# A first attention whose softmax is divided after the weighing, with its sums formed on TensorE

## The chip, the cores and the metric

The kernel runs on one core of one Trainium2 chip. The metric is device time in microseconds for one execution; 627.18 us is the median of three runs (626.81 to 630.37) of the kernel before. One execution was also profiled.

## The reference

64 sequences of 32 rows and 128 channels pass through an attention with a conditioning row ("the image"), a delta-rule block, a second local attention and a routed feed-forward with 8 experts. The change touches only the first attention:

```python
qkv = word_hidden_states @ c_attn_w + c_attn_b
q_word, k_word, v_word = jnp.split(qkv, 3, axis=-1)
k_img = img @ uk_w.T + uk_b
v_img = img @ uv_w.T + uv_b
k = jnp.concatenate([k_img, k_word], axis=1)
v = jnp.concatenate([v_img, v_word], axis=1)
scores = jnp.einsum('bhqd,bhkd->bhqk', q, k) / jnp.sqrt(jnp.float32(HDIM))
scores = jnp.where(causal[None, None], scores, jnp.float32(MASK_OUT))
scores = scores + mask
attn = jax.nn.softmax(scores, axis=-1)
out = jnp.einsum('bhqk,bhkd->bhqd', attn, v)
out = out.transpose(0, 2, 1, 3).reshape(B, S, EMBED)
out = out @ c_proj_w + c_proj_b
```

There are 16 heads of 8 channels. Every query sees one image key and 32 word keys, so a softmax row has 33 entries. Its result feeds the delta-rule block (convolutions, Gram matrices, a triangular inverse by forward substitution, filters, gates).

## The kernel before

Every engine has its own instruction queue, written out by hand in program order; semaphores (names in `wait_ge` and `then_inc`) tie them together. The first attention walks over T = 16 tiles of 128 rows (four sequences each) in a software pipeline with a function `tile1(t)` on each engine:

- TensorE (PE), L576: `project(t-3)`, `scores(t)`, `turn(t-2)`, `v_rows(t)`, `weigh(t-2)`, then `pieces`.
- VectorE (DVE), L1158: pieces that come before, `mask1(t)`, `values1(t)`, `norm1(t-1)`, `q_out` at t = 6 and 8, then pieces that come after.
- ScalarE (ACT), L901: `projected(t-3)`, `softexp(t-1)`, pieces, `turned(t-2)`, `weighed(t-2)`, `k_masked` at t = 6 and 8, last pieces.
- GpSimd (POOL), L383: `shift(t)`, which subtracts the row maximum.

`scores` (L517) makes 16 products of 32x32 weights with 132 columns, as two groups of two head groups each; between the groups PE waits for its own first group (`a_sg`), since both write the same banks. `mask1` (L1128) scales, masks and takes the maximum. `softexp` (L876) is the exponential over 528 columns. `norm1` (L1146) sums 33 columns per head, takes 16 reciprocals per row, multiplies 512 columns (the image column apart), and spreads the image weight over four sequences (`Pie1`). `turn` (L547) transposes the normalised weights and the image weights on PE; `turned` copies both out of PSUM (L886, L889). `weigh` (L557) makes 16 products of 128x32 weights by 32 columns into bank 5, `weighed` copies them to `aT1` (L895). `project` (L568) adds two products in bank 4: the image's value, already projected (`Z1`, made once by `image_projected` with `cproj`), and `cproj` by `aT1`. `projected` (L899) writes `hT`.

For t below 6 a piece that prepares image values for one of the two attentions follows each tile on PE and ACT (L493, L502, L512, L1063, L1069, L1075). From t = 8 on pieces of the first half of the delta-rule block are laid between the tiles. Half 0 projects k, q and v from `hT` (L620), ACT scales them (`taps`, L924), DVE runs a four-tap convolution (L1181, three instructions for each piece of 512 columns); DVE has k0 at t = 9, q0 and v0 at t = 10, k1 and q1 at t = 11, v1 at t = 12, ahead of `mask1` of that tile. On ACT the `taps` stand behind `softexp(t-1)`. Gates (L626), the Gram product, `sums`, `readings`, `short` and `long` follow on PE at t = 11 to 16 (L635, L650 to L653). On DVE `invert` (L1238, L1240) eliminates rows: 1 to 4 behind tile 14, 5 to 15 behind tile 15, and 16 on behind the loop. The loop there is:

```python
            for t in range(T + 1):
                if t == 9:
                    dve.wait_ge(s_wb, 16)
                tile1(t, LAST.get(t, ()), FIRST.get(t, ()))
            invert(0, 16, 24)
            scaled(0)
            invert(0, 24, 31)
```

PE's and ACT's loops run to T + 3. The second attention and the second half of the delta-rule block start on PE at L688 when DVE has written the last convolution of half 1 and the residual.

## Time and profile before

| what | value |
|---|---|
| median of three runs | 627.18 us |
| the profiled execution's own time | 628.77 us |
| its span | 625.9 us |
| PE busy | 424.9 us (68%), 8196 matmuls |
| DVE busy | 411.7 us (66%), 962 instructions |
| ACT busy | 270.9 us (43%), 646 instructions |
| POOL busy | 134.7 us (22%), 136 instructions |
| chain that ended last | PE 35%, DVE 33%, issue 13%, ACT 8%, POOL 7%, DMA 3% |

The first attention fills the span from 15.4 us to about 169 us. Busy shares are averages over all of it; what a stage is worth has to be read from its rows. In the timeline a row merges neighbouring instructions of one line; PEld is the weight load. fp32 products take two PE instructions each, transposes one.

### The profile page before, as it was taken

What the parts mean: (1) busy time and instruction counts of PE and PEld (TensorE: products, weight loads), DVE (VectorE), ACT (ScalarE), POOL (GpSimd) and SP (SyncE); (2) the same over time, 40 slices, a digit from 0 to 9 for tenths busy, and PEclk for the clock granted to TensorE, in tenths of its full rate; (3) what the DMA queues carried; (4) which work ended last, traced back from release to release, by engine and by line L of the source; (5) the groups of instructions that cost most, each with busy time, mean ns of one, the idle gap of its engine ahead of it and who ended that gap; (6) DMA issues with size and microseconds to landing.
All of it is one profiled execution on the core that took longest, in us unless ns stands there. A gap on an engine that the chain in (4) does not pass through costs nothing.

```text
span 625.9 us, 18738 instructions
## 1 busy us (share of the span) xinstructions
PE 424.9 (68%) x8196; PEld 328.0 (52%) x8196; DVE 411.7 (66%) x962; ACT 270.9 (43%) x646; POOL 134.7 (22%) x136
## 2 busy tenths in 40 slices
PE   5988786887770075985876865478788875239950
PEld 2765454545540052765766864267677765227730
DVE  0667688589999942578588887837746661614535
ACT  4345437543252345761543655176536542003410
POOL 3311101100100002012012211103222555632560
PEclk9889888796575568887886898599969996559985
DMA  9973000000000000000000000070000000111216
GB/s 293 249 176 70 2 2 1 3 3 5 3 3 1 0 1 2 2 2 6 2 3 2 4 3 1 1 269 3 2 1 3 28 18 27 43 55 41 57 36 201
DMA packets 26536, 25.39 MB, mean 41 GB/s; under 512 B 3920, under 2 KB 22576, under 8 KB 26264
## 3 DMA queue, kind: packets, MB, share of 16 engines
q1 hardware_dynamic: 24664, 20.83, 12.2%
q0 software_dynamic: 1792, 3.38, 1.7%
q8 instruction: 64, 1.05, 0.7%
q14 instruction: 16, 0.13, 0.1%
HBM read 14.61 MB, written 9.59 MB: 39 GB/s over the span
## 4 chain that ended last, share of the span: by engine, by line
PE 35%; DVE 33%; issue 13%; ACT 8%; POOL 7%; DMA 3%; SPq 0%; POOLq 0%; DVEq 0%; ACTq 0%
PE PS L688 5%; POOL xscr L423 4%; DVE AR L1181 3%; PE PS L734 3%; DVE AR L1240 3%; PE PS L827 3%; DVE AR L1238 2%; ACT AR L993 2%; PE PS L543 2%; PE PS L635 2%; PE PS L834 2%; PE PS L726 2%; DVE AR L1295 2%; PE PS L716 1%; DVE AR L1338 1%
## 5 line engine op out<-in xcount | busy, mean ns | idle before, releaser
L688 PE MATMUL PS<-XT,W 128*128 128x128 f32 x512 | 79.3, 316 | 10.7 <-ACT AR L993 7.2
L993 ACT ACTIVATE AR<-PS,W 128x128 f32<-128x128 f32 x256 | 71.5, 374 | 33.4 <-PE PS L688 33.0
L688 PEld LDWEIGHTS PS<-XT,W 128*128 128x128 f32 x512 | 73.5, 226 | 16.8 <-ACT AR L993 10.4
L400 POOL TENSOR_TENSOR AR<-AR,SM 128x544 f32<-128x544 f32 x16 | 18.9, 1183 | 214.6 <-DVE SM L1349 214.6
L409 POOL TENSOR_TENSOR AR<-AR,Cn 128x512 f32<-128x512 f32 x32 | 32.9, 1048 | 69.7 <-DVE AR L1365 69.7
L1338 DVE COPY AR<-AR 64x512 f32<-64x512 f32 x64 | 27.2, 426 | 27.7 <-ACT AR L993 26.9
L380 POOL TENSOR_TENSOR AR<-AR,SM 128x528 f32<-128x528 f32 x16 | 17.1, 1072 | 112.9 <-DVE SM L1137 112.9
L635 PE MATMUL PS<-AR 32*32 32x32 f32 x2048 | 24.3, 205 | 24.3 <-issue 24.3
L635 PEld LDWEIGHTS PS<-AR 32*32 32x32 f32 x2048 | 22.0, 116 | 29.5 <-issue 29.3
L734 PE MATMUL PS<-AR,W 128*128 128x128 f32 x256 | 37.3, 306 | 0.0
L1110 ACT ACTIVATE AR<-PS,W 128x308 f32<-128x308 f32 x32 | 16.6, 518 | 47.9 <-PE PS L827 47.9
L734 PEld LDWEIGHTS PS<-AR,W 128*128 128x128 f32 x256 | 34.2, 215 | 2.2 <-issue 0.7
L423 POOL DMA_INDIRECT xscr<-AR,SM x32 | 31.4, 981 | 15.0 <-issue 8.3
L709 PE MATMUL PS<-AR 64*64 64x64 f32 x1024 | 22.8, 241 | 16.9 <-DVE SM L1369 7.3
L1181 DVE SCALAR_TENSOR_TENSOR AR<-PS,W,AR 128x496 f32<-128x496 f32 (+2 forms) x36 | 25.5, 714 | 8.7 <-ACT AR L924 7.8
L680 PE MATMUL PS<-AR,W 128*128 128x512 f32 x8 | 7.6, 1101 | 34.6 <-DVE AR L1317 34.6
L709 PEld LDWEIGHTS PS<-AR 64*64 64x64 f32 x1024 | 20.1, 152 | 20.6 <-issue 18.5
L462 POOL DMA_INDIRECT yscr<-AR,SM x24 | 22.8, 951 | 31.9 <-DVE AR L1553 26.2
L726 PE MATMUL PS<-AR 128*32 128x68 f32 x1024 | 20.2, 228 | 8.8 <-DVE AR L1338 7.9
L1369 DVE TENSOR_TENSOR SM<-PS,W 128x8 f32<-128x8 f32 x16 | 2.6, 163 | 34.8 <-ACT AR L1023 34.8
L1015 ACT ACTIVATE AR<-PS 128x512 f32<-128x512 f32 x32 | 17.4, 598 | 17.3 <-PE PS L709 17.2
L1240 DVE TENSOR_TENSOR AR<-AR 128x30 f32<-128x30 f32 (+14 forms) x60 | 23.1, 385 | 2.1
(237 smaller groups left out, 990.9 us busy)
## 6 DMA issues: line engine op xcount, KB each, us to landing
AR<-fc SPq DMA_DIRECT2D x2, 2048.0 KB, 11.3
W<-w SPq DMA_DIRECT2D x1, 3702.5 KB, 14.7
xscr<-AR SPq DMA_DIRECT2D x1, 2451.0 KB, 21.6
yscr<-AR SPq DMA_DIRECT2D x8, 256.0 KB, 4.5
AR<-yscr SPq DMA_DIRECT2D x8, 256.0 KB, 4.6
AR<-xscr SPq DMA_DIRECT2D x16, 64.5 KB
XT<-xT SPq DMA_DIRECT2D x4, 256.0 KB, 9.0
out<-AR SPq DMA_DIRECT2D x4, 256.0 KB, 2.3
```

Of the source, the lines that this page charges most:

```text
L409: pool.tensor_tensor(PTd[:, h], PTc.rearrange("p (h o q) -> p h o q", h=H3, o=1)[:, h].broadcast_to([P, H3 // 2, 2, L]), cs("jm2").rearran ...
L423: pool.indirect_dma_start(out=xscr, out_offset=bass.IndirectOffsetOnAxis(ap=sI[:, s * T + t:s * T + t + 1], axis=0), in_=Y[:, t, :], in_of ...
L462: pool.indirect_dma_start(out=yscr, out_offset=bass.IndirectOffsetOnAxis(ap=gI[0:b - a, 3 * e + s:3 * e + s + 1], axis=0), in_=YO[0:b - a, ...
L635: ins = mm(PS[o, b, 32 * i:32 * i + 32], lhs[o, 16 * c + i, :], rhs[o, 16 * c + i, :], start=True, stop=True)
L688: ins = mm(PS[:, c // 4, (c % 4) * P:(c % 4 + 1) * P], wt(name, c * P, (c + 1) * P), x, start=True, stop=True)
L709: ins = mm(PS[o:o + 64, 4 + f, (h // 2) * 64:(h // 2 + 1) * 64], kt3[64 * f:64 * f + 64, 64 * h:64 * h + 64], PTd[64 * f:64 * f + 64, h].r ...
L726: ins = mm(PS[32 * j:32 * j + 32, 2 + c // 4, (c % 4) * 68:(c % 4 + 1) * 68], qs[:, c, 32 * j:32 * j + 32], kx3[:, c, j].rearrange("p h k ...
L734: ins = mm(bank(4, P), wt("wo3", c * P, (c + 1) * P), aT3[:, c, :], start=False, stop=(c == C3 - 1))
L993: ins = A(dst[:, c, :], PS[:, c // 4, (c % 4) * P:(c % 4 + 1) * P], ACT.Identity, bias=wt(bias, c, c + 1))
L1181: ins = dve.scalar_tensor_tensor(out=y[:, :, s:L], in0=x[:, :, 0:L - s], scalar=wt("cw" + name, 3 - s, 4 - s), in1=y[:, :, s:L], op0=ALU.m ...
L1240: link(dve.tensor_tensor(X[:, j + 1:L, 0:j], X[:, j + 1:L, 0:j], u, ALU.add))
L1338: ins = dve.tensor_copy(kx3[o, c, :, f, 1:L + 1], kpl[o, c].rearrange("p c (j n) -> p c j n", j=J))
```

## The change

Four things change together. The exponentials are no longer normalised before the transposes: ACT writes the 512 word columns (`P1`) and, in an instruction of its own, the 16 image columns (`pi1`). The sums over the keys are formed on PE in the layout of the weighed values, next to them in bank 5: one product with the constant `hi` and four with `hmv`. The image's value is weighed into the same accumulation (`Z1`, now made with the identity in place of `cproj`), so `project` has one product. And DVE takes the reciprocal of 128 columns of sums and multiplies (`divided1`) where ACT copied (`weighed`). PE's `scores` is split, with `project(t-3)` between its two groups; DVE's loop gets one more pass, t = 17.

```diff
--- before.py
+++ after.py
@@ -50,7 +50,7 @@
 EPS = 1e-9
 
 CONSTS = [("ident", P), ("hmE", P), ("ones", P), ("before", P), ("hm4", G1), ("hmv", P), ("hm16", H1),
-          ("jm4", J), ("c01", K1), ("nonc", K1), ("lowm", L * L), ("keepT", L), ("band", K3), ("jm2", 2),
+          ("hi", P), ("jm4", J), ("c01", K1), ("nonc", K1), ("lowm", L * L), ("keepT", L), ("band", K3), ("jm2", 2),
           ("rank", E), ("ebase", 2 * E), ("wbase", E), ("dummy", 2 * T), ("tok", T), ("empty", SCOLS), ("slotix", 3)]
 WEIGHTS = [("wqkv", 3 * D), ("cproj", D), ("ukT", D), ("uvT", D), ("condT", NB),
            ("bq1", 1), ("bk1", 1), ("ukb", 1), ("uvb", 1), ("cpb", 1), ("bv1", 1),
@@ -127,8 +127,8 @@
         qf = ar(0, N)
         Kx = ar(N, 2 * 16 * 4 * K1).rearrange("p (r b h k) -> p r b h k", r=2, b=16, h=4)
         S2 = ar(6272, 1056).rearrange("p (r h k) -> p r h k", r=2, h=H1)
-        P1 = ar(7328, 1056).rearrange("p (r h k) -> p r h k", r=2, h=H1)
-        Pn1 = ar(8384, 512)
+        P1 = ar(7328, 1024).rearrange("p (r n) -> p r n", r=2)
+        rT1 = ar(8384, P)
         PT1 = ar(8896, 1024).rearrange("p (r g n) -> p r g n", r=2, g=G1)
         Vx1 = ar(9920, 1536).rearrange("p (r j c) -> p r j c", r=3, j=J)
         Z1 = AR[0:64, 11456:13504].rearrange("p (t c) -> p t c", t=T)
@@ -140,8 +140,7 @@
         ubv = small(1)
         cpb2 = small(1)
         mx1 = small(2 * H1).rearrange("p (r h) -> p r h", r=2)
-        sm1 = small(H1)
-        rs1 = small(H1)
+        pi1 = small(2 * H1).rearrange("p (r h) -> p r h", r=2)
 
         vie = br(0, 1024).rearrange("p (b h) -> p b h", h=H1)
         Z2s = AR[0:64, AREA_A + 1024:AREA_A + 3072].rearrange("p (h c) -> p h c", h=H3)
@@ -227,7 +226,7 @@
         s_vie, s_z1p, s_z1 = sem("vie"), sem("z1_ps"), sem("z1_sb")
         s_ak, s_ak3, s_z2p, s_z2s, s_z2d, s_z2 = sem("ak_ps"), sem("ak_sb"), sem("z2_ps"), sem("z2_sb"), sem("z2_dram"), sem("z2_in")
         s_mk = sem("mask_sum")
-        a_sg, a_s, a_s1, a_mx, a_s3, a_p, a_pn = (sem(f"a_{n}") for n in ("sg", "s", "s1", "mx", "s3", "p", "pn"))
+        a_sg, a_s, a_s1, a_mx, a_s3, a_p, a_pi = (sem(f"a_{n}") for n in ("sg", "s", "s1", "mx", "s3", "p", "pi"))
         a_pie, a_t, a_pt, a_v, a_vx, a_pv, a_at, a_h, a_hs = (
             sem(f"a_{n}") for n in ("pie", "t", "pt", "v", "vx", "pv", "at", "h", "hs"))
         ch_v, ch_p = sem("dve_chain"), sem("pool_chain")
@@ -490,7 +489,7 @@
                 for t in range(8 * r, 8 * r + 8):
                     if t % 4 == 0 and t >= 8:
                         pe.wait_ge(s_z1, t // 4 - 1)
-                    ins = mm(PS[0:64, 6 + (t // 4) % 2, (t % 4) * P:(t % 4 + 1) * P], vie[:, J * t:J * t + J, :], wt("cproj"), start=True, stop=True)
+                    ins = mm(PS[0:64, 6 + (t // 4) % 2, (t % 4) * P:(t % 4 + 1) * P], vie[:, J * t:J * t + J, :], ident, start=True, stop=True)
                     if t % 4 == 3:
                         ins.then_inc(s_z1p, 1)
 
@@ -514,25 +513,27 @@
                 ins.then_inc(s_z2p, 1)
 
 
-            def scores(t):
-                if t % 4 == 0:
-                    pe.wait_ge(s_qsw, t // 4 + 1)
-                    pe.wait_ge(s_ksw, t + 4)
-                    pe.wait_ge(s_k00, t // 4 + 1)
-                if t == 0:
-                    pe.wait_ge(s_imgsb, 3)
-                else:
-                    pe.wait_ge(a_s1, 2 * t)
-                for g in (0, 2, 1, 3):
-                    if g % 2:
+            def scores(t, part):
+                if part == 0:
+                    if t % 4 == 0:
+                        pe.wait_ge(s_qsw, t // 4 + 1)
+                        pe.wait_ge(s_ksw, t + 4)
+                        pe.wait_ge(s_k00, t // 4 + 1)
+                    if t == 0:
+                        pe.wait_ge(s_imgsb, 3)
+                    else:
+                        pe.wait_ge(a_s1, 2 * t)
+                for g in (part, 2 + part):
+                    if part:
                         pe.wait_ge(a_sg, 2 * t + g // 2 + 1)
                     for j in range(J):
-                        o, at = slice(32 * g, 32 * g + 32), 132 * (g % 2)
+                        o, at = slice(32 * g, 32 * g + 32), 132 * part
                         ins = mm(PS[32 * j:32 * j + 32, g // 2, at:at + 132], qf[o, t * P + 32 * j:t * P + 32 * j + 32],
                                  Kx[o, (t // 4) % 2, 4 * (t % 4) + j].rearrange("p h k -> p (h k)"), start=True, stop=True)
-                    if g % 2 == 0:
+                    if part == 0:
                         ins.then_inc(a_sg, 1)
-                ins.then_inc(a_s, 1)
+                if part:
+                    ins.then_inc(a_s, 1)
 
             def v_rows(t):
                 pe.wait_ge(s_x[t // 4], 16)
@@ -545,33 +546,35 @@
                 ins.then_inc(a_v, 1)
 
             def turn(t):
-                pe.wait_ge(a_pn, t + 1)
+                pe.wait_ge(a_p, t + 1)
                 pe.wait_ge(a_pie, t + 1)
                 if t >= 1:
                     pe.wait_ge(a_pt, 2 * t)
                     pe.wait_ge(a_hs, t)
                 for g in range(G1):
-                    pe.transpose(PS[:, 2, g * P:(g + 1) * P], Pn1[:, g * P:(g + 1) * P], ident)
+                    pe.transpose(PS[:, 2, g * P:(g + 1) * P], P1[:, t % 2, g * P:(g + 1) * P], ident)
                 pe.transpose(PS[0:64, 4, 0:P], Pie1[:, t % 2].rearrange("p j h -> p (j h)"), ident).then_inc(a_t, 1)
 
             def weigh(t):
-                pe.wait_ge(a_pt, 2 * t + 1)
+                pe.wait_ge(a_pt, 2 * t + 2)
                 pe.wait_ge(a_vx, t + 1)
                 if t >= 1:
                     pe.wait_ge(a_at, t)
+                mm(PS[:, 5, 0:P], Z1[:, t, :], PiT1[0:64, t % 2], start=True, stop=False)
                 for j in range(J):
                     for g in range(G1):
-                        ins = mm(PS[32 * g:32 * g + 32, 5, 32 * j:32 * j + 32], Vx1[:, t % 3, j, 32 * g:32 * g + 32],
-                                 PT1[:, t % 2, g, 32 * j:32 * j + 32], start=True, stop=True)
+                        mm(PS[32 * g:32 * g + 32, 5, 32 * j:32 * j + 32], Vx1[:, t % 3, j, 32 * g:32 * g + 32],
+                           PT1[:, t % 2, g, 32 * j:32 * j + 32], start=False, stop=(j == J - 1))
+                mm(PS[:, 5, P:2 * P], cs("hi")[0:64], PiT1[0:64, t % 2], start=True, stop=False)
+                for g in range(G1):
+                    ins = mm(PS[32 * g:32 * g + 32, 5, P:2 * P], cs("hmv", 0, 32), PT1[:, t % 2, g], start=False, stop=True)
                 ins.then_inc(a_pv, 1)
 
             def project(t):
                 pe.wait_ge(a_at, t + 1)
-                pe.wait_ge(a_pt, 2 * t + 2)
                 if t >= 1:
                     pe.wait_ge(a_hs, t)
-                mm(PS[:, 4, P:2 * P], Z1[:, t, :], PiT1[0:64, t % 2], start=True, stop=False)
-                mm(PS[:, 4, P:2 * P], wt("cproj"), aT1[:, t % 2], start=False, stop=True).then_inc(a_h, 1)
+                mm(PS[:, 4, P:2 * P], wt("cproj"), aT1[:, t % 2], start=True, stop=True).then_inc(a_h, 1)
 
             def tile1(t, pieces=()):
                 if t < T:
@@ -584,10 +587,12 @@
                             pe.wait_ge(s_ksw, 12)
                         q_proj(t // 2 - 1)
                         k_proj(t // 2 - 1)
+                if t < T:
+                    scores(t, 0)
                 if 3 <= t < T + 3:
                     project(t - 3)
                 if t < T:
-                    scores(t)
+                    scores(t, 1)
                 if 2 <= t < T + 2:
                     turn(t - 2)
                 if t < T:
@@ -876,23 +881,18 @@
             def softexp(t):
                 act.wait_ge(a_s3, t + 1)
                 if t >= 2:
+                    act.wait_ge(a_t, t - 1)
+                A(P1[:, t % 2].rearrange("p (h k) -> p h k", h=H1), S2[:, t % 2, :, 1:K1], ACT.Exp).then_inc(a_p, 1)
+                if t >= 2:
                     act.wait_ge(a_pie, t - 1)
-                A(P1[:, t % 2].rearrange("p h k -> p (h k)"), S2[:, t % 2].rearrange("p h k -> p (h k)"), ACT.Exp).then_inc(a_p, 1)
+                A(pi1[:, t % 2], S2[:, t % 2, :, 0], ACT.Exp).then_inc(a_pi, 1)
 
             def turned(t):
                 act.wait_ge(a_t, t + 1)
                 if t >= 2:
                     act.wait_ge(a_pv, t - 1)
                 A(PT1[:, t % 2].rearrange("p g n -> p (g n)"), bank(2), ACT.Copy).then_inc(a_pt, 1)
-                if t >= 2:
-                    act.wait_ge(a_h, t - 1)
                 A(PiT1[0:64, t % 2], PS[0:64, 4, 0:P], ACT.Copy).then_inc(a_pt, 1)
-
-            def weighed(t):
-                act.wait_ge(a_pv, t + 1)
-                if t >= 2:
-                    act.wait_ge(a_h, t - 1)
-                A(aT1[:, t % 2], bank(5, P), ACT.Copy).then_inc(a_at, 1)
 
             def projected(t):
                 act.wait_ge(a_h, t + 1)
@@ -907,7 +907,6 @@
                     piece(0)
                 if 2 <= t < T + 2:
                     turned(t - 2)
-                    weighed(t - 2)
                 if t in (6, 8):
                     k_masked(t // 2 - 1)
                 for piece in last:
@@ -1143,17 +1142,19 @@
                 dve.tensor_tensor(Vx1[:, t % 3], PS[:, 3, :].rearrange("p (j c) -> p j c", j=J),
                                   cs("hmv").rearrange("p (o c) -> p o c", o=1).broadcast_to([P, J, P]), ALU.mult).then_inc(a_vx, 1)
 
-            def norm1(t):
-                dve.wait_ge(a_p, t + 1)
-                link(dve.tensor_reduce(sm1, P1[:, t % 2], AX.X, ALU.add))
-                link(dve.reciprocal(rs1, sm1))
-                if t >= 1:
-                    dve.wait_ge(a_t, t)
-                dve.tensor_tensor(Pn1.rearrange("p (h k) -> p h k", h=H1), P1[:, t % 2, :, 1:K1],
-                                  rs1.rearrange("p (h o) -> p h o", o=1).broadcast_to([P, H1, L]), ALU.mult).then_inc(a_pn, 1)
-                link(dve.tensor_tensor(sm1, P1[:, t % 2, :, 0], rs1, ALU.mult))
-                dve.tensor_tensor(Pie1[:, t % 2], sm1.rearrange("p (o h) -> p o h", o=1).broadcast_to([P, J, H1]),
+            def image1(t):
+                dve.wait_ge(a_pi, t + 1)
+                if t >= 2:
+                    dve.wait_ge(a_t, t - 1)
+                dve.tensor_tensor(Pie1[:, t % 2], pi1[:, t % 2].rearrange("p (o h) -> p o h", o=1).broadcast_to([P, J, H1]),
                                   cs("jm4").rearrange("p (j o) -> p j o", o=1).broadcast_to([P, J, H1]), ALU.mult).then_inc(a_pie, 1)
+
+            def divided1(t):
+                dve.wait_ge(a_pv, t + 1)
+                link(dve.reciprocal(rT1, bank(5, P, P)))
+                if t >= 2:
+                    dve.wait_ge(a_h, t - 1)
+                dve.tensor_tensor(aT1[:, t % 2], bank(5, P), rT1, ALU.mult).then_inc(a_at, 1)
 
             def tile1(t, pieces=(), before=()):
 
@@ -1163,7 +1164,9 @@
                     mask1(t)
                     values1(t)
                 if 1 <= t <= T:
-                    norm1(t - 1)
+                    image1(t - 1)
+                if 2 <= t < T + 2:
+                    divided1(t - 2)
                 if t in (6, 8):
                     q_out(t // 2 - 1)
                 for piece in pieces:
@@ -1396,7 +1399,7 @@
             FIRST = {9: (lambda h: convolve(h, ("k", 0)),), 10: (lambda h: convolve(h, ("q", 0), ("v", 0)),), 11: (lambda h: convolve(h, ("k", 1), ("q", 1)),),
                      12: (lambda h: convolve(h, ("v", 1)),), 13: (gram_turned,), 14: (sums_turned,)}
             LAST = {13: (v_turned, lambda h: stats(h, 2)), 14: (scale_system, mask_system, readings_out, lambda h: invert(h, 1, 5)), 15: (lambda h: invert(h, 5, 16),)}
-            for t in range(T + 1):
+            for t in range(T + 2):
                 if t == 9:
                     dve.wait_ge(s_wb, 16)
                 tile1(t, LAST.get(t, ()), FIRST.get(t, ()))
@@ -1586,6 +1589,7 @@
     c["hm4"] = (p[:, None] % 32) // D1 == np.arange(4)[None]
     c["hmv"] = (p[:, None] // L == (p[None] % 32) // D1)
     c["hm16"] = p[:, None] // D1 == np.arange(H1)[None]
+    c["hi"] = (p[:, None] < 4 * H1) & (p[:, None] % H1 == p[None] // D1)
     c["jm4"] = j[:, None] == np.arange(J)[None]
     c["c01"] = np.arange(K1)[None] <= q[:, None] + 1
     c["nonc"] = -10000.0 * (1 - c["c01"])
```

## Rows read from the trace of the kernel before

**Rows 1.** Who DVE waited for, from 158 to 226 us (total, times, longest)
```profile
DVE SM L1315 <- ACT SM L986: 0.6, 1, 0.6
```

**Rows 2.** Windows: us, then busy time (count) of PE, PEld, DVE, ACT, POOL; clock; DMA
```profile
78.50:86.30 7.80, 7.74 (x113) 4.97 (x109) 6.71 (x13) 1.98 (x7) 1.07 (x1) 0.69 0.01 2
...
143.60:166.00 22.40, 16.80 (x637) 13.87 (x631) 20.72 (x58) 6.73 (x15) 1.07 (x1) 0.58 0.02 4
166.00:224.00 58.00, 21.01 (x565) 12.10 (x564) 55.38 (x93) 21.77 (x34) 2.13 (x2) 0.56 0.00 1
```

**Rows 3.** Timeline, tiles 16 and 17: start, duration, line, idle before and releaser
```profile
161.23 0.40 DVE L1238 TENSOR_TENSOR AR<-AR 128x240 f32<-128x240 f32 x1
...
166.82 0.65 PE L564 MATMUL PS<-AR 128*32 128x32 f32 x32 [0.69 <-ACT AR L886]
```

**Rows 4.** Timeline, DVE: first and last instruction of one norm1
```profile
25.98 0.69 DVE L1148 TENSOR_REDUCE SM<-AR 128x16 f32<-128x528 f32 x1
...
27.82 0.23 DVE L1155 TENSOR_TENSOR AR<-SM,Cn 128x64 f32<-128x64 f32 x1
```

**Rows 5.** Groups of instructions by shape: DVE's reciprocals and a multiply reading PSUM
```profile
L1149 DVE RECIPROCAL SM<-SM 128x16 f32<-128x16 f32 x16 | 4.1, 254 | 0.5
...
L1225 DVE RECIPROCAL SM<-SM 128x32 f32<-128x32 f32 x2 | 0.7, 344 | 0.0
...
L1492 DVE TENSOR_TENSOR SM<-SM,PS 128x128 f32<-128x128 f32 x1 | 0.3, 273 | 0.0
```

**Rows 6.** Timeline, PE and ACT in tile 8, TensorE at full clock
```profile
67.42 0.48 PE L573 MATMUL PS<-AR 64*128 64x128 f32 x2
...
67.83 0.49 PE L574 MATMUL PS<-AR,W 128*128 128x128 f32 x2
68.25 0.18 PEld L531 LDWEIGHTS PS<-AR 32*32 32x32 f32 x16
...
68.77 0.24 PEld L531 LDWEIGHTS PS<-AR 32*32 32x32 f32 x16 [0.34 <-PE PS L531]
69.22 0.42 PEld L554 LDWEIGHTS PS<-Cn,AR 128*128 128x128 f32 x4 [0.20 <-issue]
...
69.91 0.81 PEld L543 LDWEIGHTS PS<-W,XT 128*32 128x32 f32 x32 [0.20 <-issue]
...
70.52 0.26 ACT L889 ACTIVATE AR<-PS 64x128 f32<-64x128 f32 x1
70.70 0.47 PEld L564 LDWEIGHTS PS<-AR 128*32 128x32 f32 x32
```

**Rows 7.** Timeline, PE in tile 16, at half clock
```profile
152.40 0.79 PE L573 MATMUL PS<-AR 64*128 64x128 f32 x2
153.12 0.79 PE L574 MATMUL PS<-AR,W 128*128 128x128 f32 x2
```

**Rows 8.** Timeline, PE: waits in tiles 2 and 3, ahead of 6 and behind 8
```profile
28.19 0.63 PE L554 MATMUL PS<-Cn,AR 128*128 128x128 f32 x4 [1.17 <-DVE AR L1155]
...
34.41 0.63 PE L554 MATMUL PS<-Cn,AR 128*128 128x128 f32 x4 [0.45 <-ACT hT L899]
...
52.76 1.13 PE L472 MATMUL PS<-XT,W 128*128 128x512 f32 x2 [1.17 <-ACT AR L1075]
...
74.90 1.13 PE L620 MATMUL PS<-hT,W 128*128 128x512 f32 x2 [3.61 <-DVE AR L1126]
```

**Rows 9.** Timeline, tiles 10 to 12: from project to the convolutions
```profile
84.96 0.49 PE L574 MATMUL PS<-AR,W 128*128 128x128 f32 x2
...
85.49 0.37 ACT L899 ACTIVATE hT<-PS,SM 128x128 f32<-128x128 f32 x1 [3.03 <-PE PS L574]
...
87.00 4.35 DVE L1181 SCALAR_TENSOR_TENSOR AR<-PS,W,AR 128x496 f32<-128x496 f32 x6 [1.29 <-ACT AR L924]
...
96.00 4.35 DVE L1181 SCALAR_TENSOR_TENSOR AR<-PS,W,AR 128x496 f32<-128x496 f32 x6
...
107.69 2.22 DVE L1181 SCALAR_TENSOR_TENSOR AR<-PS,W,AR 128x496 f32<-128x496 f32 x3 [2.61 <-ACT AR L924]
```

## The prediction

> **What bounds the kernel now.** The views were read in this order: the chain of waits, to see where this attention's tiles lie on it; the list of who DVE waited for; the busy time by stage; then the timeline tile by tile. Busy shares of the whole span mislead: PE and DVE are both near two thirds busy. The stages differ. From 166 to 224 us DVE is busy for 55.38 of 58 us while PE has 21.01 [rows 2], and between 158 and 226 us it waits for anybody once, for 0.6 us [rows 1]. What DVE starts at 161.23, `invert` from row 16 on [rows 3], therefore sets the end of half 0, and with it PE's start of the next phase; I find no slack behind it, so every us by which that instruction moves goes to the end. Before that, from 15 to about 157 us, PE, ACT and DVE hand one tile around, and the bound changes from tile to tile.
>
> **What DVE gains.** Of each `norm1` all but its last instruction goes: 27.82 - 25.98 = 1.84 us [rows 4]. In its place stands the divide. No row has a reciprocal of 128 columns. Sixteen columns take 254 ns and 32 take 344, 5.6 ns a column [rows 5]; 344 + 96 x 5.6 = 0.88 us, some 0.02 more for a PSUM source. The low end is that of a multiply, 0.27 us [rows 5]; the high end, four times the 32-column row, is 1.38. I take 0.92, since the two rows differ by that slope. With the multiply (0.27) and the wait between the two (0.04 as between dependent instructions, an estimate from starts 0.29 apart for 0.254 of work) the divide is 1.23 us. DVE's own work falls by 1.84 - 1.23 = 0.6 us a tile, 10 us in 16 tiles. This would be the gain if DVE's work were the only bound; what follows is why it isn't. The Trainium skill, "VectorE: DVE Perf Modes", section "First, the fixed hardware budget", says that a reciprocal is an iterated divide repeated eight times. At its 0.96 GHz that would be 8.3 ns a column, 1.07 us for 128, an estimate by that page, and 0.15 more for each divide than I take; the rows, with 5.6, bear out the iteration and not the full price.
>
> **What PE pays.** At full clock a two-instruction product of 64x128 or 128x128 weights, alone between other shapes, takes 0.41 us (67.83 - 67.42, and 68.25 - 67.83) [rows 6]. `weigh` gets two of them (the image's value and `hi`): 0.82. The four `hmv` products are 8 instructions of the shape of `v_rows`, whose 32 take 70.70 - 69.91 = 0.79: 0.20. Its start now also waits for the second copy, which ends at 70.78 where the weights load at 70.70: about 0.13. Together 1.15. At half clock a product takes 0.72 [rows 7], and `weigh` gets 1.84. Both ends: 0.5 and 1.5 at full clock, if the products pipeline (half the 0.41) or drain at each change of shape. Given back: `project` loses one product, 0.41, and the remaining one fills part of the 0.34 us in which PE waits inside `scores` (68.77) [rows 6]. Project and scores now take 69.22 - 67.42 = 1.80; they will take 0.20 + 0.41 + 0.45 = 1.06, a gain of 0.7 (1.0 at half clock). Net +0.4 a tile at full and +0.8 at half clock. Where the transposes wait for ACT's `hT`, the 0.7 is hidden and the whole 1.15 is paid. The products of `Z1` only change their moving operand: nothing. ACT's copy `weighed` (0.28) goes and a 16-column exponential of about 0.2 comes: nothing, except in the loop below. POOL and the DMA queues get nothing.
>
> **Adding it up along the order.** (1) At t = 2 the first transposes no longer wait for `norm1`, 1.17 us [rows 8], which pays the first `weigh`. At t = 3 and 4 the transposes wait for `hT`, as at 34.41 [rows 8], which ACT's image copies hold up, and at t = 5 the divide comes too late to gain, so next to nothing is given back: about 1.0 + 1.4 (part at half clock) + 1.0, so the projections of tile 6 (52.76 [rows 8]) come 3.4 us later. In tiles 6 to 8 0.7 comes back three times against three dearer weighings, partly under the wait of 3.61 us for `q_out` on DVE [rows 8]; with the divide ahead of `q_out` k0's projection (74.90) is late by 2.1.
> (2) Tile 9 lies at a granted clock of 0.69, so mostly at the 1.2 GHz level, and PE is busy for 7.74 of 7.80 us [rows 2]: +0.9. The convolution at 87.00 [rows 9] moves by 3.0.
> (3) A new loop. `project(t-3)` waits for the divide, the last thing DVE does in pass t-1; behind it on ACT, in queue order, stand `projected`, `softexp` and `taps`, and DVE's next convolution waits for those. Before, ACT's copy had long fed `project`. From the product's start to the convolution is 87.00 - 84.96 = 2.04 [rows 9], with the second exponential 0.2 more and 0.05 for the semaphore: 2.3. So the 9.00 us from convolution to convolution (96.00 - 87.00), in which DVE had no wait, become 9.00 - 1.84 + 1.23 + 2.3 = 10.7 to 10.8: the next one is late by 4.8. The one at 107.69 had 2.61 us of slack in ACT's queue [rows 9] and is late by 5.4; PE's gates and Gram products follow it.
> (4) Tiles 13 to 17 are PE's: +0.3, +0.5, then at half clock (0.58 from 143.6 [rows 2]) +0.8, +1.3, +1.3, the last two without `scores` to shorten. `weigh(15)`, which ends at 166.82 + 0.65 = 167.47 [rows 3], ends at 167.5 + 5.4 + 4.2 = 177.1.
> (5) **A new wait at the head of DVE's queue.** Pass 17 holds `divided1(15)`, and behind it stands all of `invert` from row 16. DVE got there at 161.23; it now waits for `weigh(15)` and divides: 177.1 + 0.1 + 1.23 = 178.5. Even if nothing else moved it would be 168.8, 7.6 us late. The 10 us saved earlier only make this wait longer.
>
> The sum is 178.5 - 161.2 = +17.3 us on a span of 625.9; on the profiled execution's own 628.77 that is 646.1, and since that execution was 1.6 above the median of the runs, 627.18 + 17.3 = **644 us**.
>
> **Rivals.** (a) The wait at t = 17 alone: the loop of (3) is shorter than I think, or the products pipeline. For it: PE has issue gaps that could swallow 0.5 us a tile. Then +7.6 and 1 to 5 for the last slow tiles: 636 to 640 (chance 0.20). (b) Dearer: each change of array shape costs more than the rows' 0.41 holds, and the new idle time leaves TensorE at the low clock for longer. From rows: `weigh` changes shape three times more, at the 0.2 by which 0.41 exceeds two transposes of a stream, five of which take 69.91 - 0.20 - 69.22 = 0.49 [rows 6]: +0.6 on each of about 11 tiles, 6 to 7 us; and PE's clock was 0.56 where it had 21 of 58 us to do [rows 2]. 650 to 655 (0.14). The Trainium skill, "TensorEngine Tiling (Array Packing)", section "Key Properties", has it that a change of tiling mode drains the array; by that rule the sum would be 651. The 0.41 already holds such a drain, so I don't add it. (c) **Faster**: DVE's 0.6 us a tile and the earlier transposes shorten the whole front. It decides at `weigh(15)`: it has to end before 159.9 (161.23 less a divide) instead of 167.47, so PE's front would have to shrink by 7.6 us. If it shrank by the full 10, the end would be 2.5 us earlier plus what later passes save: 620 to 625. Against it: PE gets work in every tile, and tiles 15 to 17 hang on PE and ACT alone (0.03). (d) No change: the wait at t = 17 is there, but PE comes early enough to leave less than 6 us, 621 to 633 (0.05, near the lower bound of a). (e) The stall is taken up in the later stage: the rows of DVE from 166 on leave 2.6 us idle in all, so no; in (d).
>
> **How the numbers follow.** My case has 0.58, a 0.20, b 0.14, c 0.03, d 0.05. The range 634 to 652 goes from the low end of (a), with 2 us for a front that gives something back, to the middle of (b), and leaves out about 0.16. A time within 1% (620.9 to 633.5, about what a measurement of this kernel can tell from no change) has 0.06, faster 0.02, slower 0.92.
>
> **What would show it.** In the trace after: DVE idle for some 10 us ahead of the last reciprocal of 128 columns, released by PE's `weigh`, with `invert` of 240 columns right behind; reciprocals of 0.9 us; DVE idle ahead of the convolutions of tiles 10 and 11 by 2 us or more, released by ACT's taps; transposes never again waiting for DVE's normalisation; the span from `invert` to PE's next phase unchanged near 63 us. It is wrong if `weigh(15)` ends before 168, if the divide is under 0.8 or over 1.5 us, or if the stretch behind 224 us changes by more than 2 us.

## The result, and the profile after

The changed kernel takes 635.46 us (median of four runs, 632.62 to 638.20) beside 626.99 for the kernel before (624.96 to 630.37): a ratio of 1.0129, with an interval of 1.0079 to 1.0179. It is slower, as forecast, and inside the range, but by 8.5 us and not by 17.3. (The ratios in this document leave out runs over 1.5% above the fastest of the same kernel; so a ratio can lie lower than that of the medians beside it.)

I read both traces at four landmarks: the start of POOL's `shift` of tiles 8 and 15, PE's first product of the next phase (L693 after), and the end of the span. In us:

| | before | after | difference |
|---|---|---|---|
| up to `shift(8)` | 71.68 | 69.05 | -2.6 |
| `shift(8)` to `shift(15)` | 76.33 | 81.21 | +4.9 |
| `shift(15)` to the next phase | 76.98 | 86.33 | +9.4 |
| next phase to the end | 400.9 | 395.8 | -5.1 |
| span | 625.9 | 632.4 | +6.5 |

The spans of these two executions differ by 6.5 us, the medians by 8.5. The two middle rows are the forecast's mechanism; the first and the last are where it missed. First the mechanism. The timeline of the kernel after, around the head of DVE's queue at t = 17 (start, duration, engine and line, idle before and releaser):

```profile
162.46 0.29 DVE L1157 TENSOR_TENSOR AR<-PS,AR 128x128 f32<-128x128 f32 x1
...
170.22 0.79 PE L568 MATMUL PS<-AR,Cn 64*128 64x128 f32 x2
...
171.66 0.96 DVE L1154 RECIPROCAL AR<-PS 128x128 f32<-128x128 f32 x1 [8.91 <-PE PS L570]
172.66 0.29 DVE L1157 TENSOR_TENSOR AR<-PS,AR 128x128 f32<-128x128 f32 x1
172.87 0.40 DVE L1241 TENSOR_TENSOR AR<-AR 128x240 f32<-128x240 f32 x1
...
236.59 6.51 PE L693 MATMUL PS<-XT,W 128*128 128x128 f32 x32 [3.30 <-DVE AR L1184]
```

DVE has finished the divide of tile 14 at 162.75 and stands idle for 8.91 us until `weigh(15)` is done; `invert` from row 16, which has nothing to do with that tile, starts at 172.87 and not at 161.23 [rows 3]. The list of who DVE waited for from 160 to 232 us says the same: where [rows 1] had one wait of 0.6 us, there are now two.

```profile
DVE AR L1154 <- PE PS L570: 8.9, 1, 8.9
DVE SM L1318 <- ACT SM L985: 0.6, 1, 0.6
```

Busy time by stage, windows of the kernel after with the columns of [rows 2]: the row of tile 9, that from before the stall to its end, and that behind it.

```profile
77.32:86.32 9.00, 7.48 (x120) 4.50 (x119) 6.63 (x11) 2.37 (x7) 1.07 (x1) 0.88 0.00 0
149.28:171.70 22.42, 16.49 (x657) 12.64 (x656) 12.65 (x32) 5.16 (x12) 1.07 (x1) 0.65 0.02 4
171.70:236.59 64.89, 18.89 (x531) 11.27 (x531) 61.82 (x108) 21.08 (x31) 2.10 (x2) 0.58 0.00 1
```

In the 22 us before `invert` DVE is busy for 12.65 us, where it was for 20.72 of 22.40 [rows 2]. Behind it, 61.82 of 64.89 us are busy, and from `invert` of row 16 to PE's first product it is 172.87 to 236.59 = 63.72 us, as before (161.23 to 224.99 = 63.76).

The prices. PE's `weigh` in tile 2, at full clock, and DVE's divide behind it:

```profile
26.37 0.48 PE L563 MATMUL PS<-AR 64*128 64x128 f32 x2
26.79 0.46 PE L566 MATMUL PS<-AR 128*32 128x32 f32 x32
27.17 0.49 PE L568 MATMUL PS<-AR,Cn 64*128 64x128 f32 x2
27.59 0.42 PE L570 MATMUL PS<-AR,Cn 128*32 128x128 f32 x8
27.94 1.33 PE L501 MATMUL PS<-W 128*128 128x64 f32 x10
28.21 0.94 DVE L1154 RECIPROCAL AR<-PS 128x128 f32<-128x128 f32 x1
29.19 0.29 DVE L1157 TENSOR_TENSOR AR<-PS,AR 128x128 f32<-128x128 f32 x1
```

Start to start, the image's value costs 0.42, `hi` 0.42 and the four `hmv` 0.35: 1.19, against 1.02 before the wait for the copy (0.13), which isn't there in this tile. Most of the difference is in the four `hmv`, which I had at 0.20. The divide takes 29.48 - 28.21 = 1.27, and 172.87 - 171.66 = 1.21 at the stall. I had taken 1.23.

### The profile page after: what moved, and what is told of

Same layout as the page of the kernel before. It is cut to its first block, busy times and chain, and to the rows that moved or that the text cites. A ratio compares the mean times of both kernels' runs of the same rounds, so it can differ in the third digit from the quotient of the medians.

```text
span 632.4 us, 19023 instructions
## 1 busy us (share of the span) xinstructions
PE 426.3 (67%) x8356; PEld 325.8 (52%) x8356; DVE 409.4 (65%) x930; ACT 268.1 (42%) x646; POOL 134.4 (21%) x136
## 4 chain that ended last, share of the span: by engine, by line
PE 38%; DVE 30%; issue 13%; POOL 8%; ACT 7%; DMA 3%; SPq 0%; POOLq 0%; DVEq 0%; ACTq 0%
PE PS L693 5%; DVE AR L1184 4%; POOL xscr L422 4%; PE PS L640 4%; PE PS L739 3%; PE PS L832 3%; ACT AR L992 2%; PE PS L731 2%; PE PS L544 2%; DVE AR L1243 2%; PE PS L839 2%; DVE AR L1298 2%; DVE AR L1241 2%; PE PS L721 1%; PE PS L555 1%
## 5 line engine op out<-in xcount | busy, mean ns | idle before, releaser
L693 PE MATMUL PS<-XT,W 128*128 128x128 f32 x512 | 76.1, 306 | 12.6 <-ACT AR L992 7.8
L693 PEld LDWEIGHTS PS<-XT,W 128*128 128x128 f32 x512 | 70.1, 217 | 18.8 <-ACT AR L992 10.9
L640 PE MATMUL PS<-AR 32*32 32x32 f32 x2048 | 25.0, 210 | 26.4 <-issue 26.4
L640 PEld LDWEIGHTS PS<-AR 32*32 32x32 f32 x2048 | 23.0, 122 | 31.2 <-issue 30.9
L1184 DVE SCALAR_TENSOR_TENSOR AR<-PS,W,AR 128x496 f32<-128x496 f32 (+2 forms) x36 | 25.5, 715 | 14.5 <-ACT AR L923 13.7
L461 POOL DMA_INDIRECT yscr<-AR,SM x24 | 22.8, 950 | 31.1 <-DVE AR L1556 25.4
L899 ACT ACTIVATE hT<-PS,SM 128x128 f32<-128x128 f32 x16 | 6.0, 373 | 47.4 <-PE PS L577 47.3
L1349 DVE SCALAR_TENSOR_TENSOR AR<-PS,Cn 128x272 f32<-128x272 f32 x32 | 12.6, 436 | 18.4 <-PE PS L731 18.3
```

Of the source, the lines that this page charges most:

```text
L461: pool.indirect_dma_start(out=yscr, out_offset=bass.IndirectOffsetOnAxis(ap=gI[0:b - a, 3 * e + s:3 * e + s + 1], axis=0), in_=YO[0:b - a, ...
L640: ins = mm(PS[o, b, 32 * i:32 * i + 32], lhs[o, 16 * c + i, :], rhs[o, 16 * c + i, :], start=True, stop=True)
L693: ins = mm(PS[:, c // 4, (c % 4) * P:(c % 4 + 1) * P], wt(name, c * P, (c + 1) * P), x, start=True, stop=True)
L1184: ins = dve.scalar_tensor_tensor(out=y[:, :, s:L], in0=x[:, :, 0:L - s], scalar=wt("cw" + name, 3 - s, 4 - s), in1=y[:, :, s:L], op0=ALU.m ...
```

## The experiments

Thirteen runs followed, two of them repetitions of the two kernels. The theory: the change costs by two waits (at t = 17, and divide to project to taps in tiles 10 to 12) and by PE's 80 added products (five in each of 16 tiles, 160 instructions), and something behind the next phase gives 5 to 7 us back. The rival: the prices of `weigh` and divide were simply too high, and all the rest is chance from one execution to the next.

**Both kernels once more.**

> The kernel before, unchanged, for a second trace. Question: how much of what separates the two traces ahead of tile 9 (first scores 0.77 us earlier, image products at the high clock and not the low, an issue gap of 1.22 us gone: together some 3.5 us) and behind 236 us (5.1 us won back by code that did not change) is the draw of a run. If it is the draw, this trace differs from the first one by 1 to 5 us in the same places, with the time between the first L688 and the end between 395 and 401 us. If the new kernel causes it, this trace repeats the first within 0.5 us: 400.9 us from L688 to the end, the first POOL shift of tile 8 at 71.7 us.

> The changed kernel, unchanged, for a second trace. If the differences ahead of tile 9 and behind 236 us are draws, the stretch from the first L693 to the end comes out between 395 and 401 us again, not at 395.8. The wait ahead of the last divide should come back at 8.9 us plus or minus 1.5 in either case, since both sides of it are fixed by the order of the queues.

Before: 631.43 us, `shift(8)` at 71.41, the middle stretches 76.26 and 76.97, the last 404.7. After: 648.70 us, `shift(8)` at 82.72, the middle ones 79.70 and 86.70, the last 397.8. So the two middle rows of the table and the last repeat (+3.4, +9.7, -6.9), and the first does not: the same program is 13.7 us later at `shift(8)`. The wait ahead of the last divide came back at 9.2 us. The 404.7 is neither of the two things that I had expected of it, 400.9 again or 395 to 401. Windows from `shift(2)` to `shift(5)` (the clock is the third column from the end) of the kernel after,

```profile
27.13:47.74 20.61, 18.22 (x384) 13.49 (x374) 13.21 (x25) 9.52 (x33) 3.48 (x4) 1.00 0.83 174
```

of its repetition,

```profile
29.32:58.91 29.59, 27.27 (x367) 19.67 (x356) 13.00 (x24) 9.61 (x33) 3.48 (x4) 0.60 0.58 114
```

and of the kernel before:

```profile
30.28:50.96 20.68, 18.37 (x371) 14.49 (x373) 14.15 (x31) 10.30 (x34) 3.49 (x4) 0.92 0.66 143
```

The stretch runs between the same two landmarks of the work. In the two executions of the kernel after PE's work in it is the same but for 17 of 384 instructions at its end, and at a granted clock of 1.00, the 2.4 GHz level throughout, it takes 18.2 us; at 0.60, mostly the 1.2 GHz level, 27.3. The 9 us are the clock's. The profiled execution of the kernel after was a favourable draw.

**The last divide behind `invert`.**

```diff
-            for t in range(T + 2):
+            for t in range(T + 1):
...
             inverse_turned(0)
+            divided1(T - 1)
```

> One edit of the changed kernel: divided1(15) stands behind inverse_turned(0) on DVE and no longer ahead of invert from row 16. Theory (the wait at the head of DVE's queue is on the path): DVE's 8.9 us wait vanishes, PE's next phase starts 8 to 9 us earlier than in the changed kernel, and the time falls by as much, to 626 to 628 us, no more than 1 us above the kernel before. Rival (TensorE's dearer weighing sets the end; hT of tile 15 is late either way): PE's projections of half 1 start some 4 to 8 us later than now, the convolutions of half 1 wait for them, and the time stays within 2 us of the changed kernel's 635.5.

636.31 us beside 630.64, ratio 1.0055 [1.0017, 1.0093]; I had expected 626 to 628, and missed. `shift(15)` to the next phase took 81.44, 4.9 less than the 86.33 of the kernel after (I had 8 to 9) and 4.5 more than before. The divide still takes its 1.2 us; in place of the 8.9 us of idle time stand two new waits, 3.5 us together. DVE's list from 162 to 240 us has them, with the one of 0.6 us that was there already:

```profile
DVE AR L1272 <- PE PS L640: 1.9, 1, 1.9
DVE SM L1267 <- ACT AR L960: 1.6, 1, 1.6
DVE SM L1318 <- ACT SM L985: 0.6, 1, 0.6
```

The product of PE and the variances of ACT that these two wait for had been ready when DVE came late. So 4.9 of the 8.9 us came back, and most of the rest went to the next releasers.

**ACT's taps ahead of `projected` and `softexp`.** On the kernel after, on the kernel before, and with the late divide:

```diff
             def tile1(t, pieces=(), last=()):
+                for piece in pieces:
+                    piece(0)
                 if 3 <= t < T + 3:
...
-                for piece in pieces:
-                    piece(0)
```

> One edit of the changed kernel: on ACT the pieces of tiles 9 to 12 (the taps, whose projections PE has long made) stand ahead of projected(t-3) and softexp(t-1). Theory (the loop divide, project, projected, softexp, taps, convolution): DVE's waits of 2.2, 2.4 and 3.9 us ahead of the convolutions of tiles 10, 11 and 12 shrink below 0.5 us each, the convolution of tile 12 comes 6 to 8 us earlier; the wait at t = 17 stays, but weigh(15) comes 3 to 6 us earlier, and so does the end: 629 to 633 us. Rival (PE's projections k1, q1 and v1 or the gates bind there, not ACT's queue): the convolution of tile 12 moves by less than 2 us and the time by less than 1.5.

> The kernel before with the taps of tiles 9 to 12 ahead of projected and softexp on ACT. It tells whether the gain of that order belongs to the change's loop or was there before too. DVE waited 3.9, 1.29, 0 and 2.61 us ahead of the convolutions of tiles 9 to 12. Theory (the loop is the change's): from shift(8) to shift(12) 36 to 39 us instead of 40.5, and most of it is given back by DVE's longer wait for the Gram products; the time within 2 us of the kernel before. Rival (ACT's queue bound tiles 9 to 12 before as well): the time falls by 4 us or more.

> Both edits of the changed kernel at once: taps first on ACT, and divided1(15) behind inverse_turned(0) on DVE. If the two costs add up (theory): shift(8) to shift(15) about 76 us as with taps first alone, shift(15) to PE's next stage about 81.5 as with the late divide alone, in sum 9 to 10 us less than the changed kernel and 3 to 5 more than the kernel before, and the second stage still 4 to 7 shorter than in the kernel before: a time within 3 us of the kernel before, ratio 0.996 to 1.004. Rival (one wait in the place of the other: what tiles 9 to 12 gain comes back as a wait for PE's products of half 1): no more than 5 us less than the changed kernel, ratio above 1.005.

The loop of step (3) in the timeline of the kernel after, ahead of the convolution of tile 11:

```profile
93.99 0.94 DVE L1154 RECIPROCAL AR<-PS 128x128 f32<-128x128 f32 x1
...
95.31 0.67 PE L577 MATMUL PS<-AR,W 128*128 128x128 f32 x2 [2.91 <-DVE AR L1157]
96.01 0.37 ACT L899 ACTIVATE hT<-PS,SM 128x128 f32<-128x128 f32 x1 [8.51 <-PE PS L577]
...
97.63 4.36 DVE L1184 SCALAR_TENSOR_TENSOR AR<-PS,W,AR 128x496 f32<-128x496 f32 x6 [2.37 <-ACT AR L923]
```

Divide, product and `hT` each start as the one before ends, and exponential, taps (96.92) and convolution follow in ACT's order; DVE waits 2.37 us for it, and 5.21, 2.20 and 3.93 us at the other three. With the taps ahead the chain is cut: from `shift(8)` to `shift(12)` 35.74 us and not 45.90, but by `shift(15)` only 5 of the 10 us are left (76.29 against 81.21), since DVE then arrives early at what PE has not done yet. DVE's list in taps_first, `shift(8)` to `shift(15)`, in which the Gram product leads and not the convolution:

```profile
DVE AR L1199 <- PE PS L640: 6.6, 1, 6.6
DVE AR L1205 <- PE PS L658: 3.4, 1, 3.4
DVE AR L1184 <- ACT AR L923: 3.2, 2, 2.7
```

against this in the kernel after:

```profile
DVE AR L1184 <- ACT AR L923: 13.7, 4, 5.2
DVE AR L1199 <- PE PS L640: 4.1, 1, 4.1
DVE AR L1205 <- PE PS L658: 2.1, 1, 2.1
```

Times: taps_first 637.33, ratio 1.0129 [1.0049, 1.0208], with a clock of 0.73 in the front of its profiled execution; late_taps, both waits out, 629.23 beside 630.05, ratio 0.9956 [0.9919, 0.9993]; before_taps 628.28, ratio 0.9954 [0.9916, 0.9992]. For taps_first I had expected 629 to 633 and waits below 0.5 us ahead of the convolutions, and missed; the list still has one of 2.7. The same reorder is worth 1.8 us from `shift(8)` to `shift(15)` in the kernel before (74.54), which lacked the chain, and 5 after it. With the two waits taken out the change costs nothing that the time can show, and gains nothing beyond what the reorder gives the kernel before. That is a balance and not an absence of cost: in late_taps it is still 83.18 us from `shift(15)` to the next phase, 6.2 more than before, against 1.4 less from `shift(8)` to `shift(15)` and 397.3 us in the last stretch, 3.6 less than before.

**Without the division.** The kernel after with `divided1` left out (so nothing is divided by the sums), and ACT's copy of the weighed values back in its place:

```diff
+            def weighed(t):
+                act.wait_ge(a_pv, t + 1)
+                if t >= 2:
+                    act.wait_ge(a_h, t - 1)
+                A(aT1[:, t % 2], bank(5, P), ACT.Copy).then_inc(a_at, 1)
...
-                if 2 <= t < T + 2:
-                    divided1(t - 2)
...
-            for t in range(T + 2):
+            for t in range(T + 1):
```

> The changed kernel without its division: DVE does neither the reciprocal nor the multiply, ACT copies the undivided values as in the kernel before (weighed), DVE's loop has 17 passes. PE's dearer weighing and the split scores stay. Left out: the division, so the output isn't the reference's. Theory (DVE's divide makes the loop of tiles 10 to 12 and the wait at t = 17; PE's own work adds little): from POOL's shift of tile 8 to that of tile 15 it takes 72 to 76 us, against 76.3 before and 80 to 82 changed; from there to PE's next stage 74 to 76 us, against 77.0 before and 86.5 changed; time 3 to 9 us under the kernel before. Rival (PE's 0.4 to 0.8 us a tile are the larger part): the first stretch stays above 78 us, and the time is above the kernel before.

634.23 us, ratio 0.9963 [0.9913, 1.0013]. Behind tile 15 the stretch was 75.50, so the whole of the +9.4 hangs on the divide. From `shift(8)` to `shift(15)` it was 81.78 where the theory had 72 to 76: missed. The clock was 0.74 from `shift(8)` to `shift(10)` against 0.79 after, and 26.2 us passed there against 23.9; from `shift(10)` to `shift(12)` it was 18.4 against 22.0. The clock's draw may hide what was asked, but that is argued: the rival to this expectation had "above 78", and by this number it stands. The time, expected 3 to 9 us under the kernel before, isn't told from it. So the question was asked in another way.

**Whose stretch is it?** A copy in place of the reciprocal, whose result is then not a softmax, and the sums formed twice:

```diff
-                link(dve.reciprocal(rT1, bank(5, P, P)))
+                link(dve.tensor_copy(rT1, bank(5, P, P)))
```

```diff
-                mm(PS[:, 5, P:2 * P], cs("hi")[0:64], PiT1[0:64, t % 2], start=True, stop=False)
-                for g in range(G1):
-                    ins = mm(PS[32 * g:32 * g + 32, 5, P:2 * P], cs("hmv", 0, 32), PT1[:, t % 2, g], start=False, stop=True)
+                for again in range(2):
+                    mm(PS[:, 5, P:2 * P], cs("hi")[0:64], PiT1[0:64, t % 2], start=True, stop=False)
+                    for g in range(G1):
+                        ins = mm(PS[32 * g:32 * g + 32, 5, P:2 * P], cs("hmv", 0, 32), PT1[:, t % 2, g], start=False, stop=True)
```

> The changed kernel with the reciprocal of the sums replaced by a copy of them (so the softmax is not divided): the division costs VectorE about 0.3 us less 0.94, some 0.65 us less for each of 18 tiles. If VectorE's chain divide, project, taps, convolution carries tiles 8 to 15, that stretch gets 3 to 5 us shorter than 81.2; if TensorE does, it stays within 2 us. Behind tile 15, where VectorE waits for TensorE before the division of the last tile, the stretch to the next phase gets shorter by one division alone, 0.6 us of 86.3.

> The changed kernel with the two products that form the sums made twice for each tile. At the full clock they took 0.39 + 0.35 us. If TensorE carries tiles 8 to 15, the seven tiles there get 0.7 to 1.0 us longer each (from POOL's shift of tile 8 to that of tile 15, 81.2 becomes 86 to 88 us); if VectorE and its waits for ScalarE carry them, that stretch stays within 2 us of 81.2.

| us | after | copy_recip | double_sums |
|---|---|---|---|
| `shift(8)` to `shift(12)` | 45.90 | 42.74 | 45.20 |
| `shift(12)` to `shift(15)` | 35.31 | 35.73 | 40.17 |
| `shift(15)` to the next phase | 86.33 | 87.50 | 88.74 |

Neither of the two answers holds for the whole stretch, and both hold for a part: tiles 8 to 11 are carried by the loop over DVE (four reciprocals of 0.65 less, 3.2 us shorter at the same granted clock, 0.78; doubled sums show no cost, though at a clock of 0.83), tiles 12 to 14 by PE (the shorter divide gives nothing; the doubled sums cost 4.9, of which PE's busy time shows 35.06 - 30.43 = 4.6, at a clock of 0.86 against 0.85). Over both parts the copy gave 2.7 us, where I had 3 to 5 or less than 2, and the doubled sums 4.2, where I had 5 to 7 or less than 2. For the last stretch I expected 0.6 us less from the copy, and it got longer:

```profile
175.88 0.29 DVE L1154 COPY AR<-PS 128x128 f32<-128x128 f32 x1 [10.36 <-PE PS L570]
176.21 0.29 DVE L1157 TENSOR_TENSOR AR<-PS,AR 128x128 f32<-128x128 f32 x1
176.41 0.40 DVE L1241 TENSOR_TENSOR AR<-AR 128x240 f32<-128x240 f32 x1
```

The 0.65 is there from the copy's start to `invert` (0.53 against 1.21), and DVE's earlier savings only lengthened its wait for PE, from 8.91 to 10.36, while `weigh(15)` came 1.8 us later behind `shift(15)`. As times, single executions: 638.16 and 654.91 beside 632.04.

**Where the stretch behind the next phase's first product went.** No line of it differs between the kernels. In long runs of PE's 32x32 products (L635 before, L640 after) PE stops now and then, for 0.4 to 2.8 us, with nothing waited for that the list of semaphores shows ("issue"). To move only their place, products without a use were put where PE is idle in the kernel before, 80 in one kernel (160 instructions, as many as the change adds) and 40 in another:

```diff
             read_out(0)
+            for _ in range(80):
+                mm(PS[0:32, 5, 0:32], cs("ident")[0:32, 0:32], cs("ident")[0:32, 0:32], start=True, stop=True)
             out_proj(0)
```

> The kernel before with 80 small fp32 products (160 matmuls and their weight loads, the number that the change adds to PE's stream) put in behind read_out(0), where PE waits 27 us for DVE. Their results go to a free bank and nobody reads them. Theory (PE's issue gaps in the long runs of 32x32 products lie where its stream of instructions is refilled, and a stream longer by 320 instructions has fewer of them in the second stage): the stretch from PE's first product of the second stage to the end falls from 401 to 405 us (the two traces of the kernel before) to 394 to 398 (the four traces of changed kernels), and the time by 4 to 7 us, to a ratio of 0.989 to 0.994. Rival (the shorter second stage of the changed kernels comes from the clock's history or from data that arrive earlier or later): 401 to 405 us again, ratio within 0.998 to 1.002.

> The kernel before with 40 added matmuls and not 80. Theory (position of the stream): the gaps of the diagonal line lie at other instructions than in the kernel before and in the one with 80; their sum is between or differs from both, and the stretch from the first product of the next phase to the end is 391 to 405 us. Rival (the 80 products change something at the place where they stand, such as TensorE's clock there): 40 change half as much in the stretch of the first 20 us behind them, and the gaps behind lie where they lay in the kernel before.

> The kernel before with both small edits at once: 80 matmuls of 32 columns added in front of the output projection of the first row, and ScalarE's taps ahead of the eviction and exponential of its loop. Theory (issue gaps of TensorE's diagonal products lie by the position of its instruction stream, and the pad takes them out whatever happens ahead of it): the two gains are separate, 6.4 us and 1.8 us by the runs of each, so 620 to 625 us beside 630 and the stretch from TensorE's first product of the next phase to the end near 391 to 396 us. Rival (the gaps depend on when the engines meet and not on the count of instructions): with the taps moved that stretch is back at 400 to 407 us, and the time is 627 to 631.

> The changed kernel with the same 80 added matmuls of 32 columns in front of the output projection of the first row. Theory (the kernel before has a stream whose count puts TensorE's issue gaps badly, and the change's 160 added products had already moved them): the pad gains nothing here, the stretch from the first product of the next phase to the end stays within 3 us of the changed kernel's 396 to 398 us, and the time is the changed kernel's, 634 to 640 us beside 630, a ratio of 1.007 to 1.016. Rival (every added product behind the first attention helps, by count or by what it does to the clock): that stretch falls by another 6 us or more, to 391 or less, and the ratio to 1.000 to 1.006.

The last stretch, first product of the next phase to the end: 391.4 with 80, 396.5 with 40, 395.6 with 80 and the taps ahead, 398.0 with 80 on the kernel after. (I had expected 394 to 398 for the first, the others came as expected.) The same run of 128 products, 256 instructions, in the second stage follows as timelines of PE, whose last number counts instructions. In the kernel before:

```profile
243.88 1.27 PE L635 MATMUL PS<-AR 32*32 32x32 f32 x126
246.59 1.28 PE L635 MATMUL PS<-AR 32*32 32x32 f32 x128 [1.45 <-issue]
250.05 0.22 PE L635 MATMUL PS<-AR 32*32 32x32 f32 x2 [2.17 <-issue]
```

with the taps ahead (the same instructions on PE):

```profile
238.49 1.27 PE L635 MATMUL PS<-AR 32*32 32x32 f32 x126
241.72 1.93 PE L635 MATMUL PS<-AR 32*32 32x32 f32 x128 [1.97 <-issue]
245.72 0.26 PE L635 MATMUL PS<-AR 32*32 32x32 f32 x2 [2.07 <-issue]
```

with 40 added products:

```profile
241.13 2.29 PE L635 MATMUL PS<-AR 32*32 32x32 f32 x174
244.85 0.89 PE L635 MATMUL PS<-AR 32*32 32x32 f32 x82 [1.43 <-issue]
```

with 80:

```profile
240.51 2.17 PE L635 MATMUL PS<-AR 32*32 32x32 f32 x222
244.70 0.47 PE L635 MATMUL PS<-AR 32*32 32x32 f32 x34 [2.02 <-issue]
```

in the kernel after:

```profile
255.33 2.31 PE L640 MATMUL PS<-AR 32*32 32x32 f32 x223
259.52 0.69 PE L640 MATMUL PS<-AR 32*32 32x32 f32 x33 [1.89 <-issue]
```

and in the kernel after with 80 added:

```profile
258.66 1.83 PE L640 MATMUL PS<-AR 32*32 32x32 f32 x191
262.60 0.76 PE L640 MATMUL PS<-AR 32*32 32x32 f32 x65 [2.11 <-issue]
```

The break is behind the 126th instruction in all three traces with the stream of the kernel before, and again behind the 254th; it is behind the 222nd in both with 80 products added, behind the 223rd in all seven with after's stream, and behind the 191st in both kernels with 80 products more than that (after_pad and double_sums). It doesn't matter where in time the run lies (238 to 277 us). So the place is fixed by the count of instructions ahead of it. Ahead of the run stand 3498 matmul instructions of PE in the kernel before, 3578 with 40 products added, 3658 with 80 and in the kernel after, 3818 in after_pad. Counted from the start of the program, the breaks are then behind instruction 3624 and 3752, 3752, 3880, 3881 and 4009: 128 apart, give or take one. Added instructions don't push a break along; they change the work that falls on it. The kernel before has two breaks in this run, the others one: in those, the place 128 instructions earlier lies 46 to 95 instructions into the run, and no break of 0.4 us or more shows there.

What PE waits for at these places stands in the same traces, among the DMA queues of the two pages, before and after:

```profile
q8 instruction: 64, 1.05, 0.7%
```

```profile
q8 instruction: 66, 1.08, 0.7%
```

Each of these packets has 16384 bytes. 64 of them for 8196 matmul instructions and as many weight loads are one for every 256 instructions, which is 128 matmuls with their loads, the distance of the breaks. In the run above of the kernel before, two such packets end at 245.09 and 248.56 us, and PE goes on at 246.59 and 250.05, 1.50 and 1.49 us later. Inside the runs of this line the 15 traces have 223 breaks of 0.7 us or more; 208 of them end 1.2 to 1.6 us behind the end of such a packet, and the other 15 are one place of 0.73 us in each trace. So PE waits there for its own instructions: it is through with 128 of these in 1.28 us, and from one restart to the next it took 250.05 - 246.59 = 3.46.

Over the 191 us from the first product of the next phase the breaks of the line sum to 18.6, 22.8 and 24.0 us in the three traces with before's stream, and to 13.5 and 14.9 in the two of after. The whole last stretch takes 400.9 to 407.2 us in the three and 391.4 to 398.0 in the twelve with any other count. Up to the end of the line's last run the kernel before takes 130.7 us of it and the kernel after 127.0, so 3.7 of the 5.1 us are gained there. The granted clock doesn't sort the traces so: it is 0.823 to 0.825 over this stretch in the three and 0.824 to 0.840 in the twelve, and double_sums took 395.0 us at 0.824.

In time: before_pad 623.58 beside 630.05, ratio 0.9942 [0.9880, 1.0003], so not told from no change by the interval alone (I had 0.989 to 0.994); before_pad40 621.23 in one execution; pad_taps 625.87 beside 632.04, 0.9894 [0.9823, 0.9965]. In pad_taps the front drew a clock of 0.67 in its profiled execution, `shift(8)` at 72.78. after_pad took 640.19, ratio 1.0167 [1.0102, 1.0231], just above the 634 to 640 and 1.007 to 1.016 that I had expected: the pad, worth 9.5 us of trace in the kernel before, is worth nothing on the changed one, whose last stretch was 395.8 without it. That speaks against a gain with every added product. The sum of the breaks alone doesn't make the order of the lengths, though: after_pad has 19.2 us of them and 398.0. What a break costs may depend on who is waiting for that run; this isn't shown.

## Why the prediction was right or wrong

- **What sets the end of half 0: right.** `invert` from row 16 to the next phase kept its 63.7 us, so each us at that instruction reached the next phase.
- **Prices of divide and `weigh`: right** to 0.05 and 0.2 us. The reciprocal of 128 columns takes 0.94 to 0.96; the slope of [rows 5] gives 0.88, and I had taken 0.92. The estimate from the Trainium skill, "VectorE: DVE Perf Modes", "First, the fixed hardware budget", was 1.07; the trace lies between the two and nearer to the rows. The 651 us from the Trainium skill, "TensorEngine Tiling (Array Packing)", "Key Properties", is not borne out: the changes of shape cost what the 0.41 of [rows 6] already holds (0.42 start to start).
- **Step (1), the front: its size was wrong.** I had k0's projection late by 2.1 us; `shift(8)` came 2.6 us earlier in the profiled execution, and 2.9, 5.2, 5.7 and 11.0 us later than before's 71.68 in late_divide, taps_first, late_taps and after_again. The granted clock from `shift(2)` to `shift(5)` goes with it (1.00, then 0.86, 0.73, 0.74 and 0.60; copy_recip, no_divide and double_sums were 2.5, 10.5 and 12.3 us late at 0.86, 0.60 and 0.72; after_pad, at before's 0.92, was 0.6 us earlier than before). I had carried the clock over from the trace of before. With one exception, pad_taps, no kernel with before's `weigh` drew less than 0.91 there. That the denser PE work makes the low draws commoner is only argued.
- **Step (2)**: 8.25 to 9.00 us from k0's convolution to the next, +0.75 against +0.9.
- **Step (3), the loop: right in mechanism, near in size.** The convolution at 87.00 to that at 96.00 [rows 9] was 9.00 and is now 86.32 to 97.63 = 11.31; I had 10.7 to 10.8. What I had not seen is that half of it hides a wait for PE that comes next.
- **Step (4)**: from `shift(8)` to the end of `weigh(15)` it took 102.5 us against 95.8, +6.7; I had 9.6 less the 2.1 of the front, 7.5.
- **Step (5), the wait at the head of DVE's queue: right in mechanism**, 8.9 us of idle time in its place. `weigh(15)` ended at 171.6 and not at 177.1, 4.7 us of it by step (1) and 0.8 by step (4); so the next phase was late by 11.6 us and not by 17.3.
- **"I find no slack behind it, so every us ... goes to the end", and that the stretch behind 224 us would not change by more than 2: wrong**, and this is the step that failed. It became 5.1 us shorter in the trace and 6.9 in the repeated pair, and more than 2 was a sign of being wrong by the prediction's own list. I had costed PE's 80 added products (160 instructions) by their own duration and not by the work that they put on the places where PE waits for its instructions. 17.3 less 5.7 (the front and the clock) less 5.1 is the 6.5 us of the two spans. The repeated pair, single executions, is 17.6 us apart in its spans and 17.3 in its times, the size of the forecast; that is luck, as it is made of +11.3 from the front's clock and -6.9 from the last stretch.

Rival (a), 636 to 640, came nearest in time (635.46) but not in mechanism: the loop is as long as I thought. The time lies near the low end of the range for a reason that no rival named.

## What to carry to other kernels

A wait placed at the head of an in-order queue costs all that stands behind it, even when it concerns none of it: find its releaser's end first, and put the waiting work behind the next independent block. When a loop over several engines is taken apart, look at the next releaser before booking the gain; here half came back. And a difference of 1% between two kernels of unequal instruction counts is not yet the edit's: add useless products where the engine is idle and see how far the trace moves by that alone. Here it was 9.5 us of the last stretch.
